# Token blocks gathered straight to where their rows stay, up to twelve ahead

## What was changed

A block is gathered straight into its place in `rows_all`, normalised there and transposed from there. The six slots and the copy of the row are gone. GpSimd gathers twelve blocks ahead of the step rather than five; a gather waits for the normalising of the block fifteen before it (which keeps one of 16 semaphores for one gather at a time), no longer for a free slot. ScalarE's copy of the transpose waits for the transpose of its own block, no longer for the normalising of it and what follows.

```diff
+    GATHERS = 16
-        row_in = sb("row_in", [P, 6, ROW])
-        gathered = sems("gathered", 6)
+        gathered = sems("gathered", GATHERS)
             def gather(n):
-                wait(pool, block_kept, n.number - 5)
+                wait(pool, normed, n.number - (GATHERS - 1))
                 pool.indirect_dma_start(
-                    out=row_in[:, n.number % 6, :], out_offset=None, in_=rows_dram,
+                    out=rows_all[:, n.number, :], out_offset=None, in_=rows_dram,
                     in_offset=bass.IndirectOffsetOnAxis(ap=aim[:, n.number:n.number + 1], axis=0))\
-                    .then_inc(gathered[n.number % 6], 16)
+                    .then_inc(gathered[n.number % GATHERS], 16)
...
             def step2(m):
-                if (m + 5).valid(BLOCKS):
-                    gather(m + 5)
+                if (m + 12).valid(BLOCKS):
+                    gather(m + 12)
...
-            for n in range(5):
+            for n in range(12):
                 gather(At(0, n))
...
             def keep_block(n):
-                act.wait_ge(normed, (n + 1).number)
-                act.activation(xT_all[:, bass.ds(n.number, 1), :], blkT_ps[n.half][:, None, 0:P], ACT.Copy)
-                act.activation(rows_all[:, bass.ds(n.number, 1), :], row_in[:, n.number % 6, None, :], ACT.Copy)\
-                    .then_inc(block_kept, 1)
+                act.wait_ge(turned, (n + 1).number)
+                act.activation(xT_all[:, n.number], blkT_ps[n.half][:, 0:P], ACT.Copy).then_inc(block_kept, 1)
...
             def normalise(n):
-                act.wait_ge(gathered[n.number % 6], 16 * (n.number // 6 + 1))
-                row = row_in[:, n.number % 6]
+                act.wait_ge(gathered[n.number % GATHERS], 16 * (n.number // GATHERS + 1))
+                row = rows_all[:, n.number]
...
-                pe.transpose(blkT_ps[n.half][:, 0:P], row_in[:, n.number % 6, 0:D], ident[:]).then_inc(turned, 1)
+                pe.transpose(blkT_ps[n.half][:, 0:P], rows_all[:, n.number, 0:D], ident[:]).then_inc(turned, 1)
```

## What the kernel has to compute

```python
qkv = jnp.einsum('bnd,ed->bne', x, W_qkv)            # q, k, v of 128 each
attn = softmax(jnp.einsum('bnd,bmd->bnm', q * 128 ** -0.5, k))
x = layernorm(x + jnp.einsum('bnm,bmd->bnd', attn, v))
scores = softmax(x @ gate_w.T)                       # 8 experts
top_scores, sel = top_k(scores, 2)                   # two experts for a token
# for each token: sum over its two experts e of
#   top_score * ((silu(x @ w1[e]) * (x @ w3[e])) @ w2[e]),  w1, w3: 128x256, w2: 256x128
x = layernorm(x + ffn)
```

## Baseline

| | |
|---|---|
| time, median of 3 runs | 398.33 us (398.26 to 398.52) |
| the profiled execution: time, span | 398.95 us, 397.2 us |
| TensorE matmul busy | 358.7 us (90%) |
| VectorE busy | 262.8 us (66%) |
| ScalarE busy | 207.9 us (52%) |
| GpSimd busy | 248.8 us (63%) |
| gathers of blocks (L479) | 64 of 984 ns |
| scatters to the output (L498) | 64 of 996 ns |
| copy of a row to `rows_all` (L595) at the stage's start | 0.30 us |
| software DMA queue (192 indirect transfers) | 13.32 MB, 11.7% of 16 DMA engines' span |

### One profiled run, no edit

One profiled execution on the slowest core, in us unless ns is written; L12 is line 12 of the kernel. 1 busy time (PEld: TensorE's weight loads), 2 busy tenths in 40 slices (PEclk: granted clock), 3 DMA queues, 4 the chain that ended last, 5 costly groups with the idle time before them and its releaser, 6 DMA issues.

```text
span 397.2 us, 10306 instructions
## 1 busy us (share of the span) xinstructions
PE 358.7 (90%) x2888; PEld 339.7 (86%) x2888; DVE 262.8 (66%) x1246; ACT 207.9 (52%) x722; POOL 248.8 (63%) x347
## 2 busy tenths in 40 slices
PE   6999999999996447999999999999999999999960
PEld 5889999999995336999999999999999999999960
DVE  3588888898898852444556667566655665677660
ACT  3777777777784103554545555555554555323320
POOL 2037777777777756232316787777777777555554
PEclk9999999999999556999999999999999999999995
DMA  2364223222221116565656666666666656555610
GB/s 73 110 216 132 76 64 85 83 66 82 78 65 47 40 34 227 192 209 190 214 185 221 229 223 225 224 215 214 214 221 215 215 208 222 218 222 213 229 59 26
DMA packets 41939, 62.38 MB, mean 157 GB/s; under 512 B 6169, under 2 KB 18849, under 8 KB 41889
## 3 DMA queue, kind: packets, MB, share of 16 engines
q1 hardware_dynamic: 35744, 48.45, 33.9%
q0 software_dynamic: 6144, 13.32, 11.7%
HBM read 12.10 MB, written 8.75 MB: 52 GB/s over the span
## 4 chain that ended last, share of the span: by engine, by line
PE 62%; POOL 18%; issue 10%; DVE 5%; DMA 2%; ACT 1%; DVEq 0%; POOLq 0%; ACTq 0%
PE bank L764 21%; PE bank L773 10%; POOL out_dram L498 8%; PE bank L669 7%; PE bank L684 7%; POOL row_in L479 7%; PE bank L659 4%; PE bank L677 3%; PE bank L653 3%; POOL rstd L490 2%; PE bank L648 2%; PE bank L752 2%; DMA xv<-in_L_attn_x_dram 1%; POOL var L487 1%; DVE nmax L844 1%
## 5 line engine op out<-in xcount | busy, mean ns | idle before, releaser
L764 PE MATMUL bank<-xT_all,w_now 128*128 x1248 | 168.8, 279 | 4.4 <-DVE gated L1064 2.9
L764 PEld LDWEIGHTS bank<-xT_all,w_now 128*128 128x128 f32 x1248 | 153.6, 194 | 7.6 <-issue 7.5
L600 ACT ACTIVATE act<-bank 128x256 f32<-128x256 f32 x156 | 59.8, 383 | 119.0 <-PE bank L764 114.7
L1064 DVE TENSOR_TENSOR gated<-act,bank 128x256 f32<-128x256 f32 x156 | 64.6, 414 | 48.2 <-ACT act L600 46.4
L773 PE MATMUL bank<-w2s,gated 128*128 x624 | 95.9, 277 | 0.1
L479 POOL DMA_INDIRECT row_in<-rows,aim x64 | 63.0, 984 | 45.1 <-ACT rows_all L595 29.9
L773 PEld LDWEIGHTS bank<-w2s,gated 128*128 128x128 f32 x624 | 81.9, 191 | 0.3 <-issue 0.3
L498 POOL DMA_INDIRECT out_dram<-res,token x64 | 63.7, 996 | 26.0 <-issue 15.8
L458 POOL DMA_INDIRECT rows<-rows,place x64 | 65.4, 1021 | 18.1 <-issue 17.3
L1073 DVE SCALAR_TENSOR_TENSOR rows_all<-bank,rows_all 128x128 f32 x156 | 54.1, 347 | 28.7 <-issue 24.6
L605 ACT ACTIVATE row_in<-row_in 128x128 f32<-128x128 f32 x64 | 31.5, 492 | 16.8 <-DMA row_in<-rows,aim 16.8
(11 more groups left out here) (148 smaller groups left out, 483.7 us busy)
## 6 DMA issues: line engine op xcount, KB each, us to landing
w_now<-w SPq DMA_DIRECT2D x156, 256.0 KB
xv<-in_L_attn_x_dram SPq DMA_DIRECT2D x32, 128.0 KB, 2.4
w<-in_L_ffn_w_dram SPq DMA_DIRECT2D x2, 1024.0 KB, 6.1
w2s<-in_L_ffn_w_dram SPq DMA_DIRECT2D x2, 512.0 KB, 5.6
rows<-rows,place POOLq DMA_INDIRECT x64, 2.5
row_in<-rows,aim POOLq DMA_INDIRECT x64, 2.7
out_dram<-res,token POOLq DMA_INDIRECT x64, 2.8
w_in<-in_L_attn_W_qkv_dram SPq DMA_DIRECT2D x1, 192.0 KB
```

Source lines behind the costliest of these rows:

```text
L600: act.activation(act1[:, k], h_ps[k][:, 0:HC * P], ACT.Silu).then_inc(act_ready, 1)
L764: ins = pe.matmul(h_ps[k][:, c * P:(c + 1) * P], w_now[:, slot, c * P:(c + 1) * P], xT_flat[:, bass.ds(column, P)], start=True, stop=True)
L1064: ve.tensor_tensor(gated[:, 2 * m.half + k], act1[:, k], h_ps[k][:, HC * P:2 * HC * P], ALU.mult)\
```

## Timing with the edit

New time over old: 0.9966, so close to no change.

The kernel after the change takes 397.11 us (median of 10 runs, 396.84 to 398.44); the kernel before, run beside it, 398.52 us (10 runs). The ratio is 0.9966, with a 95% interval of 0.9951 to 0.9980: some 1.4 us faster. The profiled execution took 397.71 us with a span of 395.9 us, against 398.95 and 397.2 before.

A forecast was written before the change was run, and what follows sets the result against it. The prediction took TensorE to set the pace at first, then GpSimd from around 240 to 329 us. Gains of 1.2 us from gather depth and 0.2 from an earlier first matmul made 1.4 us: 396.9 us, range 395.9 to 397.8.

The forecast's parts named there:

- ScalarE waits for TensorE anyway, so its copy is worth nothing in the steady state.: In the steady state, taking the row's copy of 0.30 us per block from ScalarE gains nothing, as ScalarE waits for TensorE.
- GpSimd sets the pace in the middle, and gathers twelve ahead end seven steps sooner.: From around 240 to 329 us, GpSimd is 0.35 us slower per two steps; seven steps regain TensorE's pace, 1.2 us.
- The stretch begins and runs as before.: GpSimd's pace-setting stretch starts where it did, waiting for VectorE's means; no GpSimd instruction gets cheaper, 6.18 us per two steps.
- The first matmul starts 0.2 us sooner.: At the stage's start, the first matmul no longer waits for the copy of the row and starts about 0.2 us sooner.
- After the last gather nothing changes.: At the kernel's end, behind the last gather, the change was to make no difference to the time.
- The rival: an early train of gathers crowds the weight loads.: In the stage's first 20 us, ten more transfers make TensorE wait, costing 2.4 us, giving 399.3 us; chance of slower 0.05.

## Afterwards

### Why the prediction was right in its time and wrong in its terms

The prediction was 396.9 us (395.9 to 397.8), faster; measured are 397.11 us against 398.52. The main cause of the measured outcome is a term that the prediction had at nothing: without the copy of the row TensorE's step takes 2.79 rather than 2.91 us, which brings about 2 us, and a longer closing drain of GpSimd takes 2.2 us of what the whole change gains. With the copy and its slots alone removed, gathers still five ahead on 6 semaphores, the kernel took 395.80 us against 398.80, a ratio of 0.9921 (0.9894 to 0.9947); the whole change, which adds the depth and ten semaphores to that, 0.9966 (0.9951 to 0.9980). That the predicted time came out was luck: errors of both signs cancelled, as the sum below shows. Two lines of the page before hid the main term: ScalarE's longest idle time, which TensorE's matmuls `up` ended, and the small idle time ahead of the transposes (L752).

```profile
L600 ACT ACTIVATE act<-bank 128x256 f32<-128x256 f32 x156 | 59.8, 383 | 119.0 <-PE bank L764 114.7
...
L752 PE MATMUL bank<-ident,row_in 128*128 128x128 f32 x64 | 20.5, 321 | 2.2 <-ACT row_in L605 2.2
```

- *ScalarE waits for TensorE anyway, so its copy is worth nothing in the steady state.* This step failed. In the kernel before, ScalarE worked off its share of a step in order: activation, copy of the transpose, copy of the row, normalising of the next block. The transpose on TensorE waited for that normalising: it ended at 163.31 and the weight load of the transpose began at 163.36. ScalarE's idle time (some 115 us, waiting for the matmuls `up` on TensorE) hid that its last work of the step was on TensorE's path. The page before counted only 2.2 us of such waits for the 64 transposes (L752), but for 48 of them the load stood 0.05 us behind the end of the normalising. In all four kernels without the copy a step took 2.79 us where TensorE set the pace, in all three with it 2.91 us, whatever the depth. The changed wait of the transpose's copy has no part in this: that copy starts 0.28 us behind the start of the activation ahead of it in both kernels. The Trainium skill, "Perfetto Trace Analysis", section "Tensor Engine Instruction (MATMUL, LD_WEIGHTS)", says that ScalarE is a strict first-in-first-out engine while TensorE can pull weight loads ahead of matmuls in flight. The trace agrees: ScalarE's rows start in the same order in every step, and without the copy the transpose's load starts 0.11 us ahead of its matmul, before 0.01 us.
- *GpSimd sets the pace in the middle, and gathers twelve ahead end seven steps sooner.* The mechanism held: its stretch of 6.18 us per two steps ended seven steps sooner, and the next ten steps took 26.07 rather than 27.96 us. The size was 1.2 us, worked out with TensorE at 5.83 us per two steps; at 5.58 it is 3.5 x 0.60 = 2.1, and 1.9 was measured. With the copy put back and the depth kept, the same ten steps gained 0.92 us.
- *The stretch begins and runs as before.* It began 2 us sooner, because TensorE's quicker steps bring the first means sooner. But in the three kernels that gather twelve ahead, GpSimd is held once for 1.26 us ahead of a gather, in the four with five ahead for 0.44 us between two small operations. Between the 1st and the 18th deviation the change lost 0.65 us against the kernel before, about what the longer hold comes to (1.07 us beyond the usual idle time against 0.29). So of the 1.9 us that depth and the quicker step brought at the stretch's end, about a third was gone already.
- *The first matmul starts 0.2 us sooner.* It started 6.47 us after the first gather rather than 6.61: 0.14 us, close.
- *After the last gather nothing changes.* This failed too. GpSimd's last instruction, a drain, grew from 2.93 to 5.13 us. Sixteen semaphores in the otherwise unchanged kernel made it 4.56 us and the kernel 1.0036 of its time; thirteen instead of sixteen in the changed kernel took 0.49 us off. The Trainium skill, "Perfetto Trace Analysis", section "Sequencer-only Instruction (DRAIN, etc)", says that the profile's span of such an instruction starts when its semaphores are satisfied, so the 5.13 us would be its own execution. The trace agrees as far as it goes: the wait for the last scatter is a record of its own, which ended at 390.36 us, and the drain began at 390.57. What the drain does in that time is not shown. The profile's views do not list it; what showed it is that the last scatter came 3.4 us sooner and the end only 1.2.
- *The rival: an early train of gathers crowds the weight loads.* It cost the changed kernel nothing that shows. Gathers ran 1.25 us apart from 147 to 179 us, and between 159 and 204 us ScalarE's normalising, one for each step of TensorE, came 2.79 to 2.83 us after the one before it but for two, at 3.02 and 3.16 us; the first deviation came 60.07 us after the first gather, and 60.09 with only the copy gone, where the train ended at 157 us. But the rival is not ruled out. In two other kernels with the long train TensorE waited once for a load of its weights `w_now`: with the copy kept, 16 slots and gathers twelve ahead, a load took 5.26 us and TensorE idled 0.55 us; with the copy gone, 16 semaphores and gathers placed five ahead, 5.19 and 0.80 us. In the five other kernels no such load issued from 155 to 200 us took over 4.4 us. Each kernel was traced once, and the train was not varied alone.

The sum of the profiled executions, after less before: -0.27 (first stage, untouched) - 1.97 (first gather to first deviation) + 0.65 (to the 18th) - 1.89 (to the 23rd) + 0.06 (to the last scatter) - 0.02 (to the drain) + 2.20 (drain) = -1.24 us, which is the difference of the spans, 395.927 - 397.165. The forecast of 1.4 us came out, by luck, because two gains that were not foreseen, of some 2 us from the step and 0.7 more from the stretch's end, met two losses that were not foreseen, 0.65 us and 2.2 us.

The depth itself brought little. For the change and for the kernel with the copy gone, five ahead and 16 semaphores, the ratios are 0.9966 and 0.9987, with intervals that overlap; with the copy kept, depth and 16 semaphores gave 1.0049 against 1.0036 for 16 semaphores alone.

### What to carry to other kernels

An engine with half its time idle can still be on the path in every step: look at what it does last before another engine's instruction starts, and measure the gap between the two (0.05 us for 48 of 64 blocks here), not its busy share. When a change alters buffers and semaphores, compare the end of the two traces as well, from the last transfer to the end of the span: there the cost of the means can eat the gain. And when the sum comes out right, check the terms one by one, since errors of opposite sign cancel.

### What the runs showed of the hardware that was not expected

- GpSimd's closing drain took the same time, to the nanosecond, in kernels that share two numbers, the semaphores of the gathers and how far ahead these are placed: 2.926 us with 6 semaphores for its gathers and five ahead (two kernels), 4.559 with 16 and five (two kernels), 5.131 with 16 and twelve (two kernels), 4.641 with 13 and twelve. That is 0.163 us for each semaphore that its gathers signal, from 6 to 16 and from 13 to 16 alike, and 0.57 us for seven gathers of depth. Why it depends on either was not tried.
- The one hold of GpSimd in the middle stretch came at nearly the same count in every kernel: after its 113th indirect transfer with twelve ahead (idle 1.26 us where 0.19 is usual), after its 114th with five ahead (0.44 where 0.15 is usual). The releasers that the view names there do not explain it: in the changed kernel the gather at 238.19 us needs 25 normalised blocks, and the 25th was normalised by 215.7 us. What holds GpSimd was not tried and stays open.
- About every 12 us the last of the sixteen parts of a load of `w_now` landed late. In the kernel before, six loads between 155 and 210 us had their last part over 0.7 us behind the fifteenth (at 171.00: fifteen parts after 2.27 us, the last after 3.79), and during each of them a packet of 16 KB of the instruction queue was moved (there at 172.26, 1.18 us). With the long train of gathers the fifteenth part of the two loads of 5.19 and 5.26 us also came later, after 3.36 and 2.97 us. That the packet delays the part was not tested.
